# Turning x3 of six node-graph pairs with VectorE blocks and DRAM transfers instead of TensorE transposes

## The chip, the cores and the metric

The kernel runs on one Trainium2 chip. All 8 cores run the same program, each on its own eighth of the batch: 128 graphs in all, 16 graphs (8 pairs) on a core. The weights are copied to every core. Nothing is exchanged between the cores. The metric is the device time in microseconds (us) of the slowest core.

## The reference, cut to what is computed

Each of four layers is followed by a residual sum and a normalization over the 256 features. `x` is 128 graphs x 128 nodes x 256 features in float32, `adj` is 128 x 128 x 128.

```python
def _L0_gnn_ref(x, adj, W):
    deg = jnp.sum(adj, axis=-1, keepdims=True)
    agg = jnp.einsum('bij,bjf->bif', adj, x) / jnp.maximum(deg, EPS)
    return jax.nn.relu(jnp.einsum('bnf,of->bno', jnp.concatenate([x, agg], axis=2), W))
def _L1_gnn_ref(X, adj, mask, Wqk, Wv):
    q, k = jnp.split(X @ Wqk, 2, axis=-1)
    agg = jnp.einsum('bij,bjd->bid', adj, k * mask[:, :, None])
    w = inv_scale * mask * jnp.einsum('bid,bid->bi', q, agg)
    return jax.nn.softmax(w, axis=1)[:, :, None] * (X @ Wv)
def _L2_gnn_ref(x, adj, W1, b1, gamma, beta, W2, b2):
    h = layer_norm(jax.nn.relu(hypergraph_conv(x, adj, W1, b1)), gamma, beta)
    return hypergraph_conv(h, adj, W2, b2) + x
def _L3_gnn_ref(X, A, Wv, bv, aw, ab, Wk, bk):
    Xw = X @ Wv + bv
    e = leaky_relu((Xw @ aw[:d, 0])[:, None, :] + (Xw @ aw[d:, 0])[:, :, None] + ab[0], negative_slope=0.2)
    alpha_matrix = A * jnp.exp(e)
    transition = alpha_matrix / (jnp.sum(alpha_matrix, axis=-1, keepdims=True) + 1e-12)
    H, Xk = 0, X
    for k in range(3):
        H = H + Xk @ Wk[k] + bk[k]
        Xk = jnp.einsum('bij,bjd->bid', transition, Xk)
    return jax.nn.relu(H)
x = _layernorm(x + _L0_gnn_ref(x, adj, L0_gnn_W))                       # x1
x = _layernorm(x + _L1_gnn_ref(x, adj, nodemask, L1_gnn_Wqk, L1_gnn_Wv))  # x2
x = _layernorm(x + _L2_gnn_ref(x, adj, ...))                            # x3
x = _layernorm(x + _L3_gnn_ref(x, adj, ...))                            # the output
```

The inputs and the output are float32. The change touches the passage from x3 to the last layer: the matrix product `X @ Wk[k]` needs x3 with the features on the partitions, while x3 is made with the nodes there.

## The kernel before, in words

A core works through 8 **pairs** of graphs, numbered 0 to 7. A pair goes through some 90 **tasks**, each written as `name:pair`: `convolve:3` is the last matrix product of the third layer for pair 3. A task is one to six instructions of one engine, ends by raising a semaphore, and begins with waits on the semaphores of the tasks whose results it reads and of the last readers of the buffer that it overwrites.

Every engine has an order written out by hand: PE_ORDER, DVE_ORDER, ACT_ORDER, POOL_ORDER, and SP_ORDER for the DMA issues. An engine takes its tasks strictly in that order, so a task that waits holds up all that stand behind it. In PE_ORDER the number behind the @ is the PSUM bank; UNIT_SPLIT, UNIT_MIDDLE and the like name the buffer that each tile of each pair gets, in the order of use.

To keep float32 precision, a matrix that enters a product is split in a rounded part ("hi", made by ScalarE) and the rest ("lo", a subtraction); a product is then three matmuls (lines 722 to 724: hi hi, hi lo, lo hi).

The tasks around the change, for one pair, with their engine, line and what they do:

- `convolve` (PE, L722 to L724): 6 matmuls, the product of the third layer. `sum_x3` (DVE, L1367, two instructions): its result scaled, plus x2 twice. `stats_x3` (DVE, L1254, two), `moments_x3` (DVE, L1262, two), `root_x3` (POOL, L656 to L661, four): mean and 1/sqrt(variance). `make_x3` (ACT, L1050, two): x3, normalized, nodes on the partitions.
- `flip_x3` (PE, L742, four 128x128 transposes into a PSUM bank): x3 with the features on the partitions. `round_x3T` (ACT, L1040) makes hi out of the bank, `split_x3T` (DVE, L1239) makes lo from the bank and hi.
- `hop_two_a` and `hop_two_b` (PE, 6 matmuls each, one graph each): x3 times Wk[2] and the two score columns; they wait for `split_x3T`. `bias_scores` (DVE, L1375), `spread_scores` (PE, L942, two transposes), `sum_edges` and `exp_edges` (ACT, L1141 and L1147), `weigh_edges` (DVE, L1389, with the adjacency `adj_c` that `load_adj_c` fetches), `invert_rows` (DVE), `norm_rows` (ACT, L1153), `flip_edges` (PE, two transposes), `round_edgesT` (ACT), `split_edgesT` (DVE): the transition matrix.
- `round_xw2` (ACT, L1134), `split_xw2` (DVE): the hop-two product split. `hop_one` (PE, 18 matmuls), `round_hop`, `split_hop`, `hop_zero` (PE, 20 matmuls; for pair 7 cut in `zero_a` and `zero_b`), `sum_out`, `stats_out`, `moments_out`, `root_out`, `make_out`, `store`: the last layer's end.
- Of the third layer: `hidden_a`, `hidden_b` (PE, 6 matmuls each), `scale_b` (DVE), `relu_hidden` (ACT), `flip_h_a`, `flip_h_b` (PE, four transposes each), `project` (PE, 24 matmuls), `scale_projected` (DVE), `round_projected` (ACT), `split_projected` (POOL, L634).

The order that the change replaces reads like this on PE, in the stretch of x3 (lines 38 to 40):

```python
    flip_edges:1@7 flip_x3:2@3 convolve:6@6 hop_one:0@0 convolve:7@2 hop_two_a:2@4 flip_x3:3@1 flip_x3:4@5 hop_two_b:2@3
    hop_one:1@7 hop_two_a:3@6 spread_scores:2@0 hop_two_b:3@2 hop_two_b:4@1 hop_two_a:4@3 spread_scores:3@4 flip_x3:5@5
    flip_x3:6@0 flip_x3:7@7 hop_zero:0@2 spread_scores:4@6 flip_edges:2@4 hop_two_a:5@5 flip_edges:3@0 hop_two_a:6@1
```

Of the kernel before, what the change touches and what calls it, by code (L numbers as in the profile page):

```python
# [12 lines left out]
P = 128  # L13
# [14 lines left out]
    flip_x1:4@2 values:2@3 weigh:2@5 spread:1@1 aggregate:6@4 keys:3@0 keys:4@5 flip_x1:5@2 weigh:3@1 weigh:4@4 gather_w:1@0
    aggregate:7@5 keys:5@1 self:6@0 weigh:5@2 self:7@4 values:3@7 make_mean:0@5 spread:3@6 values:4@1 mix:0@0 values:5@2
    mix:1@4 hidden_a:0@6 hidden_b:0@5 hidden_b:1@0 flip_x1:6@4 gather_w:3@6 hidden_a:1@5 flip_h_b:0@6 keys:6@4 flip_x1:7@5  # L30
    values:6@6 flip_h_a:0@3 spread:5@4 weigh:6@0 flip_h_a:1@5 keys:7@4 values:7@0 weigh:7@7 gather_w:5@4 mix:2@3
    flip_h_b:1@5 project:0@4 spread:7@7 mix:3@1 hidden_b:2@2 hidden_a:2@3 hidden_a:3@7 convolve:0@4 hidden_b:3@5
    gather_w:7@1 flip_h_a:2@3 flip_h_b:2@2 mix:4@7 mix:5@4 project:1@1 hidden_b:4@6 hidden_a:4@0 hidden_a:5@7 flip_h_a:3@4
    hidden_b:5@1 convolve:1@3 project:2@5 flip_h_a:4@2 mix:6@0 flip_x3:0@6 mix:7@4 flip_h_b:3@3 flip_h_b:4@5 hidden_b:6@2
    convolve:2@0 hop_two_a:0@6 project:3@7 flip_h_a:5@1 flip_h_b:5@4 hidden_a:6@3 hidden_a:7@0 hop_two_b:0@5 convolve:3@7
    spread_scores:0@1 flip_h_b:6@4 flip_h_a:6@3 hidden_b:7@2 project:4@0 flip_h_a:7@4 flip_h_b:7@1 flip_edges:0@3
    flip_x3:1@2 project:5@5 hop_two_b:1@6 convolve:4@0 hop_two_a:1@3 project:6@4 spread_scores:1@2 project:7@1 convolve:5@5
    flip_edges:1@7 flip_x3:2@3 convolve:6@6 hop_one:0@0 convolve:7@2 hop_two_a:2@4 flip_x3:3@1 flip_x3:4@5 hop_two_b:2@3
    hop_one:1@7 hop_two_a:3@6 spread_scores:2@0 hop_two_b:3@2 hop_two_b:4@1 hop_two_a:4@3 spread_scores:3@4 flip_x3:5@5
    flip_x3:6@0 flip_x3:7@7 hop_zero:0@2 spread_scores:4@6 flip_edges:2@4 hop_two_a:5@5 flip_edges:3@0 hop_two_a:6@1  # L40
    hop_two_b:5@3 hop_two_b:6@6 hop_one:2@2 hop_one:3@4 flip_edges:4@0 hop_two_a:7@7 spread_scores:5@3 spread_scores:6@5
    hop_one:4@1 hop_two_b:7@6 hop_zero:1@2 spread_scores:7@0 flip_edges:5@3 flip_edges:6@5 hop_zero:2@6 hop_one:5@7
# [1461 lines left out]
```

## Time and profile before

| what | us |
|---|---|
| median of 3 runs (212.36 to 213.32) | 212.52 |
| the profiled execution, whole | 213.9 |
| its span on the slowest core (core 5), first to last instruction | 212.1 |
| spans of the eight cores | 209.4 to 212.1 |
| PE (TensorE matmul) busy | 199.6, 94% |
| DVE (VectorE) busy | 152.8, 72% |
| ACT (ScalarE) busy | 145.1, 68% |
| POOL (GpSimd) busy | 123.5, 58% |

The profile is one execution, taken on core 5. A matmul is shown from its start to its modelled end, and matmuls overlap, so what a matmul costs the engine is the distance from one start to the next, not its shown duration. Idle time of an engine that does not set the end costs nothing. "SPq" is the queue on which SyncE issues DMAs. All tiles of one size share a buffer in the kernel, so x3 appears under the name `units_middle`, and its split parts as `units_split`.

### The profile page before, as it was taken

Reading aid. Unit: us, or ns where it says so; the run is one execution under the profiler, and the core shown is the slowest. Engines: PE = TensorE matmul, PEld = TensorE weight load, DVE = VectorE, ACT = ScalarE, POOL = GpSimd, SP = SyncE. Lnnn points to the kernel's source line nnn. Section 1 sums busy time; section 2 is a strip of 40 time slices with the busy share of each in tenths; the row PEclk is TensorE's granted clock in tenths of the full one; section 3 lists DMA queues with packets and bytes.
Section 4 is the critical chain, followed back from the end, with each engine's and each line's share of the span. In section 5 each row is a group of like instructions: output and inputs, shape, how many; then the busy total and the mean of one; then the engine's idle time right before and its main releaser. Section 6 shows DMA issues by size and latency. Waiting matters only on the chain.

```text
span 212.1 us, 4755 instructions; the slowest of 8 cores (209.4 to 212.1 us)
## 1 busy us (share of the span) xinstructions
PE 199.6 (94%) x1536; PEld 192.2 (91%) x1536; DVE 152.8 (72%) x518; ACT 145.1 (68%) x330; POOL 123.5 (58%) x233
## 2 busy tenths in 40 slices
PE   4399999999999999999999999999999999999980
PEld 4299999999899997999898999899999999999980
DVE  1225688658539576999799999996997883695472
ACT  4448889998984587767647494983479886554332
POOL 3175989999899999365546546945384020031343
PEclk9959999999999999999999999999999999999996
DMA  5999876327320000000000000000000011002113
GB/s 119 257 244 336 223 216 169 105 59 258 112 72 5 0 2 3 0 0 3 2 0 5 0 0 0 5 25 5 11 14 3 25 53 51 28 3 99 49 53 148
DMA packets 10261, 14.62 MB, mean 69 GB/s; under 512 B 1398, under 2 KB 5884, under 8 KB 10236
## 3 DMA queue, kind: packets, MB, share of 16 engines
q1 hardware_dynamic: 10236, 14.31, 22.8%
q8 instruction: 13, 0.21, 0.4%
q14 instruction: 12, 0.10, 0.2%
HBM read 12.21 MB, written 2.10 MB: 67 GB/s over the span
## 4 chain that ended last, share of the span: by engine, by line
PE 91%; DMA 4%; DVE 1%; POOL 1%; issue 0%; SPq 0%; POOLq 0%; ACT 0%
PE bank L722 24%; PE bank L723 24%; PE bank L724 24%; DMA xT_in<-in_nodes_t 4%; PE bank L742 3%; PE bank L838 3%; PE bank L879 3%; PE bank L898 3%; PE bank L869 2%; PE bank L949 1%; PE bank L942 1%; PE bank L752 1%; PE bank L967 1%; PE bank L761 0%; PE bank L772 0%
## 5 line engine op out<-in xcount | busy, mean ns | idle before, releaser
L722 PE MATMUL bank<-w_hi,units_split 128*128 128x256 f32 (+1 forms) x160 | 51.4, 321 | 3.1 <-DVE units_split L1412 3.1
L723 PE MATMUL bank<-w_lo,units_split 128*128 128x256 f32 (+1 forms) x160 | 49.8, 311 | 0.0
L724 PE MATMUL bank<-w_hi,units_split 128*128 128x256 f32 (+1 forms) x160 | 49.8, 311 | 0.0
L1239 DVE TENSOR_TENSOR units_split<-bank,units_split 128x512 fp32r<-128x512 f32 x40 | 26.8, 682 | 12.4 <-ACT units_split L1040 9.8
L722 PEld LDWEIGHTS bank<-w_hi,units_split 128*128 128x128 f32 x160 | 31.4, 196 | 4.4 <-issue 3.3
L724 PEld LDWEIGHTS bank<-w_hi,units_split 128*128 128x128 f32 x160 | 31.3, 195 | 1.4
L723 PEld LDWEIGHTS bank<-w_lo,units_split 128*128 128x128 f32 x160 | 31.3, 196 | 1.1
L656 POOL TENSOR_TENSOR mean_minus<-moments,minus_one 128x2 f32<-128x2 f32 x31 | 6.1, 198 | 41.1 <-DVE moments L1262 41.0
L1050 ACT ACTIVATE units_middle<-units_middle,offset,rstd 128x256 f32<-128x256 f32 x48 | 26.1, 595 | 5.5 <-POOL offset L661 5.3
L1040 ACT ACTIVATE units_split<-bank 128x512 fp32r<-128x512 f32 x40 | 23.6, 599 | 8.6 <-PE bank L724 6.9
L658 POOL TENSOR_TENSOR rstd<-variance_eps,minus_half 128x2 f32<-128x2 f32 x39 | 27.1, 694 | 3.1
L1254 DVE BATCH_NORM_STATS2 stats<-units_middle 128x6 f32<-128x256 f32 x48 | 17.6, 412 | 2.0 <-POOL units_middle L682 1.8
L722 PE MATMUL bank<-units_split,units_split_half 128*128 128x256 f32 x64 | 18.5, 289 | 0.0
L722 PE MATMUL bank<-wk_hi,units_split 128*128 128x256 f32 x64 | 18.1, 283 | 0.0
L724 PE MATMUL bank<-wk_hi,units_split 128*128 128x256 f32 x64 | 18.1, 282 | 0.0
L723 PE MATMUL bank<-units_split,units_split_half 128*128 128x256 f32 x64 | 18.0, 282 | 0.0
L723 PE MATMUL bank<-wk_lo,units_split 128*128 128x256 f32 x64 | 18.0, 281 | 0.0
L724 PE MATMUL bank<-units_split,units_split_half 128*128 128x256 f32 x64 | 18.0, 281 | 0.0
L634 POOL TENSOR_TENSOR units_split<-units_middle,units_split 128x512 fp32r<-128x512 f32 x8 | 10.4, 1306 | 6.7 <-ACT units_split L1059 6.5
L1349 DVE SCALAR_TENSOR_TENSOR units_wide<-bank,dn_col,b_all 128x512 f32<-128x512 f32 x16 | 11.6, 742 | 2.0 <-PE bank L724 2.0
L1050 ACT ACTIVATE y_out<-y_out,offset,rstd 128x256 f32<-128x256 f32 x14 | 7.6, 597 | 7.8 <-POOL offset L661 7.8
L1126 ACT ACTIVATE units_split<-bank 128x512 fp32r<-128x512 f32 x16 | 9.0, 594 | 5.4 <-PE bank L898 5.3
(165 smaller groups left out, 613.5 us busy)
## 6 DMA issues: line engine op xcount, KB each, us to landing
xT_in<-in_nodes_t SPq DMA_DIRECT2D x8, 256.0 KB, 8.1
x_in<-in_nodes SPq DMA_DIRECT2D x8, 256.0 KB, 3.8
out<-y_out SPq DMA_DIRECT2D x7, 256.0 KB, 2.0
adjT_in<-in_nodes_t SPq DMA_DIRECT2D x8, 128.0 KB, 7.7
adj_in<-in_nodes_t SPq DMA_DIRECT2D x8, 128.0 KB, 6.2
masks_in<-in_nodes SPq DMA_DIRECT2D x8, 128.0 KB, 4.0
units_wide<-in_w SPq DMA_DIRECT2D x2, 512.0 KB, 4.0
adj_c<-in_nodes_t SPq DMA_DIRECT2D x8, 128.0 KB, 2.3
```

Of the source, the lines that this page charges most:

```text
L634: pool.tensor_tensor(flat(of(lo, t)), flat(of(full, t)), flat(of(hi, t)).bitcast(F32), ALU.subtract).then_inc(S[task], 1)
L658: last = pool.tensor_tensor(rstd[:, norm, t.pair], variance_eps[:, norm, t.pair], minus_half[:], ALU.pow)
L722: pe.matmul(dst, rows[0], columns[0], start=start, stop=False)
L723: pe.matmul(dst, rows[0], columns[1], start=False, stop=False)
L724: return pe.matmul(dst, rows[1], columns[0], start=False, stop=stop)
L742: last = pe.transpose(bank[:, at:at + P], src[:, b, c * P:(c + 1) * P], ident[:, :])
L1040: act.activation(as_row(of(dst, t)), bank_of(source, t)[:, 0:width], ACT.Copy)\
L1050: last = act.activation(x, x, ACT.Identity, bias=offset[:, norm, t.pair, b:b + 1], scale=rstd[:, norm, t.pair, b:b + 1])
L1126: act.activation(flat(of(hT_hi[b], t)), bank_of(source, t)[:, :], ACT.Copy).then_inc(S[task], 1)
L1239: dve.tensor_tensor(as_row(of(lo, t)), bank_of(source, t)[:, 0:width], as_row(of(hi, t)).bitcast(F32), ALU.subtract)\
L1254: last = dve.bn_stats(stats[:, norm, t.pair, b], of(NORMED[norm], t)[:, b])
L1349: dve.scalar_tensor_tensor(of(hidden, t)[:, b], bank_of(product, t)[:, :], dn_col[:, t.pair, b:b + 1], b1_all[:], ALU.mult, ALU.add).then_ ...
```

## The change

For pairs 1 to 6 x3 is no longer turned by TensorE. VectorE turns the whole tile of a pair, 128 partitions x 512 float32, within each 32x32 block (`block_x3`, one instruction). One DMA sends the result to a scratch area in DRAM (`send_x3`, 256 KB), and four DMAs fetch it back, each filling 32 partitions, with the blocks in their final place (`fetch_x3`; the pieces that lie together are 32 float32, 128 bytes, so one fetch DMA moves 512 pieces). `round_x3T` then reads the fetched tile in SBUF instead of a PSUM bank, and the rest, lo, is made by GpSimd (`lower_x3T`) instead of VectorE. Pairs 0 and 7 keep the TensorE way. The fetch of a pair waits in SyncE's queue until its own send has landed. The same code could do it for x1 (`BY_BLOCKS`), but its list is empty. `count` now takes every semaphore value from the written order.

All five orders and the buffer plans are written anew, those of the first layers too. The parts on which the argument rests:

```diff
 PE_ORDER, after:
+    flip_x3:0@6 hidden_a:6@7 hidden_a:7@1 convolve:2@4 project:3@2 flip_h_b:5@0 flip_h_b:6@6 flip_h_a:5@7 flip_h_a:6@3
+    hop_two_a:0@5 hop_two_b:0@4 project:4@1 project:5@0 convolve:3@7 convolve:4@3 spread_scores:0@2 hidden_b:7@4
+    hop_two_b:1@5 convolve:5@1 project:6@0 flip_edges:0@7 flip_h_b:7@2 flip_h_a:7@6 hop_two_b:2@4 hop_two_a:1@3 hop_one:0@0
+    spread_scores:1@7 convolve:6@2 hop_two_a:2@6 hop_zero:0@1 spread_scores:2@3 project:7@5 flip_edges:1@7 flip_edges:2@0
+    hop_two_a:3@2 hop_two_b:3@1 hop_one:1@3 hop_one:2@4 convolve:7@6 hop_two_b:4@5 spread_scores:3@7 hop_zero:1@0
+    hop_zero:2@1 flip_edges:3@2 hop_two_a:4@3 flip_x3:7@4 hop_two_b:5@6 spread_scores:4@7 hop_two_a:5@0 hop_one:3@1
 ACT_ORDER, after:
+    relu_hidden:7 norm_rows:0 round_x3T:2 make_x3:3 round_edgesT:0 round_h_b:7 round_h_a:7 round_projected:6 round_xw2:1
+    round_hop:0 sum_edges:1 exp_edges:1 make_x3:4 round_x3T:3 round_xw2:2 sum_edges:2 exp_edges:2 norm_rows:1 norm_rows:2
+    round_edgesT:1 round_edgesT:2 make_out:0 round_projected:7 round_xw2:3 make_x3:5 round_x3T:4 round_hop:1 make_x3:6
+    round_hop:2 sum_edges:3 exp_edges:3 norm_rows:3 round_x3T:5 make_x3:7 round_edgesT:3 round_x3T:6 round_x3T:7 round_xw2:4
 DVE_ORDER, after:
+    split_edgesT:2 bias_scores:3 split_xw2:3 block_x3:5 split_hop:1 block_x3:6 split_hop:2 sum_x3:7 stats_x3:7 weigh_edges:3
 POOL_ORDER, after:
+    split_projected:3 split_projected:4 split_projected:5 root_x3:3 lower_x3T:2 root_h:7 split_projected:6 root_x3:4
+    lower_x3T:3 root_out:0 root_x3:5 root_x3:6 split_projected:7 lower_x3T:4 root_x3:7 lower_x3T:5 root_out:1 lower_x3T:6
 SP_ORDER, after:
+    load_w2:0 load_bias:0 send_x3:1 fetch_x3:1 send_x3:2 fetch_x3:2 load_adj_c:2 send_x3:3 fetch_x3:3 load_adj_c:3 send_x3:4
+    load_adj_c:4 fetch_x3:4 store:0 send_x3:5 send_x3:6 fetch_x3:5 fetch_x3:6 load_adj_c:5 store:1 load_adj_c:6 load_adj_c:7
...
+BY_BLOCKS = dict(x1=(), x3=(1, 2, 3, 4, 5, 6))
...
+        blocks = dict(x1=unit("x1_blocks", [PAIR, FC, 4, 32]), x3=unit("x3_blocks", [PAIR, FC, 4, 32]))
+        turned = dict(x1=unit("x1T_turned", [PAIR, FC, N]), x3=unit("x3T_turned", [PAIR, FC, N]))
...
+            def send(name):
+                def go(t):
+                    sp.wait_ge(S["block_" + name], count("block_" + name, t.pair))
+                    there = scratch[name][BY_BLOCKS[name].index(t.pair)]
+                    sp.dma_start(there.rearrange("p b c k i -> p (b c k i)"), as_row(of(blocks[name], t)))\
+                        .then_inc(sent[name][BY_BLOCKS[name].index(t.pair) % 2], 16)
+                return go
+
+            def fetch(name):
+                def go(t):
+                    n = BY_BLOCKS[name].index(t.pair)
+                    free(sp, name + "T_turned", t)
+                    wait_sent(sp, name, t.pair)
+                    there = scratch[name][n]
+                    for k in range(4):
+                        sp.dma_start(of(turned[name], t)[32 * k:32 * k + 32].rearrange("j b c (a i) -> j (b c) a i", i=32),
+                                     there[:, :, :, k].rearrange("(a j) b c i -> j (b c) a i", a=4)).then_inc(fetched[name][n % 2], 16)
+                return go
...
+            def lower_turned(name, hi, lo):
+                def go(t):
+                    pool.wait_ge(S[f"round_{name}T"], count(f"round_{name}T", t.pair))
+                    pool.tensor_tensor(of(lo, t), of(turned[name], t).rearrange("p b c n -> p c b n"), of(hi, t).bitcast(F32), ALU.subtract)\
+                        .then_inc(S[f"lower_{name}T"], 1)
+                return go
...
+            def wait_split(name, t):
+                task = f"lower_{name}T" if t.pair in BY_BLOCKS[name] else f"split_{name}T"
+                pe.wait_ge(S[task], count(task, t.pair))
...
+            def turned_source(name, t):
+                if t.pair in BY_BLOCKS[name]:
+                    wait_fetched(act, name, t.pair)
+                    return of(turned[name], t).rearrange("p b c n -> p c b n")
+                act.wait_ge(S["flip_" + name], count("flip_" + name, t.pair))
+                return bank_of("flip_" + name, t)[:, :].rearrange("p (c b n) -> p c b n", c=FC, b=PAIR)
...
+            def block(name):
+                def go(t):
+                    dve.wait_ge(S["make_" + name], t.done())
+                    free(dve, name + "_blocks", t)
+                    dve.transpose(as_row(of(blocks[name], t)), flat(of(NORMED[{"x1": N_X1, "x3": N_X3}[name]], t)))\
+                        .then_inc(S["block_" + name], 1)
+                return go
```

## Rows read from the trace of the kernel before

**Rows 1.** The page: share of the span by engine (busy us, share, instructions).
```profile
PE 199.6 (94%) x1536; PEld 192.2 (91%) x1536; DVE 152.8 (72%) x518; ACT 145.1 (68%) x330; POOL 123.5 (58%) x233
```
**Rows 2.** Windows by stage: from:to, length, busy us per engine, PEclk, DMA share, GB/s.
```profile
10.60:16.30 5.70, 5.67 (x26) 5.70 (x27) 1.48 (x8) 2.81 (x9) 4.14 (x4) 0.50 0.99 250
16.30:100.00 83.70, 83.48 (x664) 80.49 (x662) 61.04 (x235) 68.06 (x156) 69.49 (x108) 1.00 0.33 97
100.00:150.00 50.00, 50.00 (x360) 46.50 (x359) 45.17 (x115) 32.57 (x64) 28.37 (x52) 1.00 0.01 4
150.00:205.00 55.00, 55.00 (x466) 54.72 (x466) 39.83 (x144) 35.10 (x90) 15.97 (x46) 1.00 0.11 37
```
**Rows 3.** The chain in time, flip_x3 of pairs 1 to 7: start, us, what.
```profile
141.88 0.44 PE bank L742 x4
154.24 0.44 PE bank L742 x4
158.97 0.94 PE bank L742 x8
166.08 1.31 PE bank L742 x12
```
**Rows 4.** Timeline of PE inside hop_one:5: start, duration, line.
```profile
187.30 0.29 PE L722 MATMUL bank<-wk_hi,units_split 128*128 128x256 f32 x1
187.42 0.28 PE L723 MATMUL bank<-wk_lo,units_split 128*128 128x256 f32 x1
```
**Rows 5.** Groups by line: count, busy us, mean ns of one, idle before and releaser.
```profile
L1239 DVE TENSOR_TENSOR units_split<-bank,units_split 128x512 fp32r<-128x512 f32 x40 | 26.8, 682 | 12.4 <-ACT units_split L1040 9.8 <-ACT units_middle L1074 2.2
L1040 ACT ACTIVATE units_split<-bank 128x512 fp32r<-128x512 f32 x40 | 23.6, 599 | 8.6 <-PE bank L724 6.9 <-PE bank L879 1.5
L634 POOL TENSOR_TENSOR units_split<-units_middle,units_split 128x512 fp32r<-128x512 f32 x8 | 10.4, 1306 | 6.7 <-ACT units_split L1059 6.5
L1389 DVE CUSTOM_DVE_ANT_0 units_narrow<-units_narrow,adj_c 128x128 f32<-128x128 f32 x16 | 4.1, 294 | 1.9 <-ACT units_narrow L1147 1.9
L1197 DVE TENSOR_TENSOR w_lo<-units_middle,w_hi 128x512 fp32r<-128x512 f32 x1 | 0.7, 693 | 4.6 <-ACT w_hi L999 4.6
L1212 DVE COPY beta_all<-bank 128x256 f32<-128x256 f32 x1 | 0.4, 402 | 0.0
```
**Rows 6.** Timeline of the x3 stage: start, duration, what; the last bracket is idle time.
```profile
160.66 1.09 ACT L1050 ACTIVATE units_middle<-units_middle,offset,rstd 128x256 f32<-128x256 f32 x2
160.75 0.23 DVE L1375 TENSOR_TENSOR scores<-bank,score_bias 128x2 f32<-128x2 f32 x2
160.90 0.24 DVE L1262 BATCH_NORM_AGGREGATE moments<-stats 128x2 f32<-128x6 f32 x2
161.21 0.20 POOL L656 TENSOR_TENSOR mean_minus<-moments,minus_one 128x2 f32<-128x2 f32 x1 [0.58 <-DVE moments L1262]
161.67 0.63 ACT L1134 ACTIVATE units_split<-bank 128x256 fp32r<-128x256 f32 x2
163.75 0.63 ACT L1141 ACTIVATE units_narrow<-bank,scores 128x128 f32<-128x128 f32 x2
165.35 0.42 ACT L1147 ACTIVATE units_narrow<-units_narrow 128x256 f32<-128x256 f32 x1
```
**Rows 7.** DMA issues: name, count, KB each, median us from issue to landing.
```profile
xT_in<-in_nodes_t SPq DMA_DIRECT2D x8, 256.0 KB, 8.1
out<-y_out SPq DMA_DIRECT2D x7, 256.0 KB, 2.0
adj_c<-in_nodes_t SPq DMA_DIRECT2D x8, 128.0 KB, 2.3
```
**Rows 8.** Issue times on SyncE's queue of adj_c, ns min/median/max.
```profile
L539 SPq DMA_DIRECT2D adj_c<-in_nodes_t x8: 327/328/1027, 56.5 to 180.9; - x8
```
**Rows 9.** Windows around one adj_c load and around one store; columns as in Rows 2.
```profile
166.60:169.60 3.00, 3.00 (x28) 3.00 (x27) 2.48 (x13) 2.66 (x9) 0.00 (x0) 1.00 0.13 44
193.60:196.60 3.00, 3.00 (x28) 3.00 (x27) 1.70 (x5) 0.12 (x2) 0.34 (x2) 1.00 0.23 87
```

More of the change, by code:

```diff
@@ L28 @@
[L28 to L42, printed above, removed]
@@ new lines @@
+    spread_scores:1@7 convolve:6@2 hop_two_a:2@6 hop_zero:0@1 spread_scores:2@3 project:7@5 flip_edges:1@7 flip_edges:2@0
+    hop_two_a:3@2 hop_two_b:3@1 hop_one:1@3 hop_one:2@4 convolve:7@6 hop_two_b:4@5 spread_scores:3@7 hop_zero:1@0
+    hop_zero:2@1 flip_edges:3@2 hop_two_a:4@3 flip_x3:7@4 hop_two_b:5@6 spread_scores:4@7 hop_two_a:5@0 hop_one:3@1
+    spread_scores:5@2 hop_two_a:6@4 hop_two_a:7@7 hop_two_b:6@3 flip_edges:4@5 hop_two_b:7@0 flip_edges:5@6
+    spread_scores:6@2 hop_zero:3@1 spread_scores:7@5 hop_one:4@2 hop_one:5@3 flip_edges:6@4 flip_edges:7@6 hop_zero:4@0
@@ L97 @@
-    relu_hidden:6 double_x2:6 double_x2:7 round_h_b:6 round_h_a:6 sum_edges:0 round_xw2:0 exp_edges:0 relu_hidden:7
-    norm_rows:0 round_h_a:7 round_h_b:7 round_edgesT:0 round_x3T:1 round_projected:4 round_projected:5 round_xw2:1
-    sum_edges:1 exp_edges:1 round_projected:6 norm_rows:1 round_projected:7 round_x3T:2 round_edgesT:1 make_x3:3 round_hop:0
-    make_x3:4 make_x3:5 round_x3T:3 make_x3:6 round_xw2:2 round_x3T:4 make_x3:7 sum_edges:2 round_hop:1 round_xw2:3
-    exp_edges:2 sum_edges:3 round_x3T:5 round_x3T:6 norm_rows:2 exp_edges:3 round_xw2:4 norm_rows:3 sum_edges:4
@@ L450, in graph_layers @@
         zeroed = sem("zeroed")
+        sent, fetched = ({name: [sem(f"{name}_{what}{i}") for i in range(2)] for name in BY_BLOCKS if BY_BLOCKS[name]} for what in ("sent", "fetched"))
+        scratch = {name: nc.dram_tensor(f"{name}_turned", [max(1, len(pairs)), P, PAIR, FC, 4, 32], F32, kind="Internal").ap()
+                   for name, pairs in BY_BLOCKS.items()}
         def by_slot(name, buffer):
@@ L560, in _ @@
                 load_xT=load_xT, load_adjT=load_adjT, load_adj=load_adj, load_x=load_x, load_masks=load_masks, load_adj_c=load_adj_c,
+                send_x1=send("x1"), send_x3=send("x3"), fetch_x1=fetch("x1"), fetch_x3=fetch("x3"),
                 store=store, store_a=store_graph(0, "store_a", "make_a"), store_b=store_graph(1, "store_b", "make_b"),
@@ L832, in weigh @@
                 bank = take(t, "weigh")
[L833 to L834 removed]
+                pe.wait_ge(S["copy_keys"], count("copy_keys", t.pair))
+                if t.pair in BY_BLOCKS["x1"]:
+                    wait_fetched(pe, "x1", t.pair)
+                    whole = of(turned["x1"], t).rearrange("p b c n -> p c b n")
+                else:
+                    pe.wait_ge(S["copy_x1T"], count("copy_x1T", t.pair))
+                    whole = of(x1T, t)
                 for b in range(PAIR):
                     for c in range(FC):
[L838 removed]
+                        last = pe.matmul(bank[:, b * N:(b + 1) * N], of(keysT, t)[:, c, b], whole[:, c, b],
                                          start=c == 0, stop=c == FC - 1)
@@ L1071, in copy_x1T @@
             def copy_x1T(t):
-                act.wait_ge(S["flip_x1"], t.done())
+                act.wait_ge(S["flip_x1"], count("flip_x1", t.pair))
                 free(act, "x1T_whole", t)
@@ L1288, in reduce_w @@
                 dve.wait_ge(S["weigh"], t.done())
-                dve.wait_ge(S["mask_adj"], t.done())
+                dve.wait_ge(S["mask_adj"], count("mask_adj", t.pair))
                 for b in range(PAIR):
```

259 lines of the change are left out of this document (140 added, 119 removed).

## The prediction

> **What bounds the kernel now.** I read the page's shares first. TensorE (PE) is busy for 94% of the span, VectorE (DVE) for 72%, the others for less [rows 1]. A share is an average over stages, so the windows come next: PE is busy for 83.48 of 83.70 us, 50.00 of 50.00 and 55.00 of 55.00 in the three stretches from 16.3 to 205.0 us, at the full clock (2.4 GHz, PEclk 1.00); only from 10.6 to 16.3 us is the granted clock 0.50, its lower level of 1.2 GHz [rows 2]. So there is no gap on PE to close: the time falls only if PE gets less to do, and it rises by whatever PE is newly made to wait. What an engine needs in its own stretch is the second thing to see: DVE is busy for 45.17 of the 50 us from 100 to 150, so it has little to give there, while GpSimd (POOL) has 15.97 of 55.00 us after 150, and the DMA engines are almost idle from 100 on, at shares of 0.01 and 0.11 [rows 2].
>
> **What is removed.** The chain in time shows what a flip costs PE: four transposes take 0.44 us, two flips together 0.94, three 1.31 [rows 3]. Six flips, those of pairs 1 to 6, are 0.44 + 0.44 + 0.94 + 2/3 of 1.31 = 2.69 us; at 0.44 each they are 2.64. I take **2.6 us off PE**. All other PE work stays, in another order. DVE loses six subtractions of 0.68 us (L1239), 4.1 us [rows 5].
>
> **What is added to the engines.** A block transpose of 128 x 512 float32 is not in this trace. From above I bound it by 1.39 us, twice a two-operand subtraction of the same shape in SBUF, 0.69 us (L1197); from below by 0.40 us, a copy of half the columns (L1212) [rows 5]. I take 0.69, as that row has the shape and the memory: six are 4.1 us, so DVE comes out even (from -1.7 to +4.2 us). `round_x3T` reads SBUF instead of a PSUM bank; I leave it at 0.60 us (L1040). `lower_x3T` is a subtraction on POOL with the shape of L634, 1.31 us [rows 5]: six are 7.9 us, in stretches where POOL is less than 60% busy [rows 2]; they cost nothing as throughput, but each stands in POOL's order ahead of later `root` tasks and in the path of its own pair.
>
> **What is added as waiting.** SyncE gets six sends and 24 fetch DMAs. A send is a store of 256 KB like `out`, 2.0 us from issue to landing; an issue takes 0.33 us [rows 7, 8]. The fetch is the unknown: four DMAs with 512 pieces of 128 bytes each, where no transfer of the trace can be read with so many pieces. One `adj_c` load has 128 pieces (one per partition) of 1024 bytes, one store 128 of 2048 bytes. The windows give 0.13 x 3 us x 16 engines / 128 = 49 ns per piece and 0.23 x 3 x 16 / 128 = 86 ns [rows 9]. A line through both is 12 ns and 37 ns per KB, so 17 ns for 128 bytes (an estimate): a fetch DMA occupies the engines for 512 x 17 / 16 = 0.54 us, against 0.39 for `adj_c`. The last of four issues starts 3 x 0.33 = 1.0 us after the first, `adj_c` lands 2.3 us after its issue [rows 7, 8], and the data is later by 0.15 + 3 x (0.54 - 0.33) = 0.8. Together **4.1 us** from the first issue to the landing. Lower end: 1.0 + 2.3 = 3.3. Upper end: each like `xT_in` in the crowded start, 8.1 [rows 7], so 9.1. I take 4.1, since the queues are empty here as they are around `adj_c`.
>
> **What hides it.** In the new order each fetch lies beside PE work of other pairs. I compare, for the tightest places, the chain with the PE work written between its two ends: 0.12 us per 256-column matmul [rows 4], 0.11 per transpose [rows 3], 0.07 us per hand-over between engines (161.14 to 161.21, [rows 6]).
>
> Pair 5. The chain starts at the end of `hop_two_b:3`, because ACT has to make `round_xw2:3` before `make_x3:5`, and ends at `hop_two_b:5`: `bias_scores:3` 0.23, `round_xw2:3` 0.63, `make_x3:5` 1.09, `round_x3T:4` 0.60, `round_hop:1` 0.60, `make_x3:6` 1.09, `block_x3:6` 0.69, the issue of `send_x3:6` 0.33 (it stands ahead of `fetch_x3:5`), the fetch 4.1, `round_x3T:5` 0.60, `lower_x3T:5` 1.31 [rows 5, 6, 8]. That is 11.3, plus seven hand-overs 0.5 and the last matmul's tail of 0.28 - 0.12 = 0.2 [rows 4]: 12.0. PE has between them `hop_one:1` and `:2` (36 matmuls), `convolve:7`, `hop_two_b:4` and `hop_two_a:4` (18), `hop_zero:1` and `:2` (40) and 8 transposes: 94 x 0.12 + 0.9 = 12.2. **Margin 0.2 us.**
>
> Pair 4. On SyncE `fetch_x3:4` stands behind `load_adj_c:4`, which waits for `weigh_edges:2`. From the end of `spread_scores:2`: 0.63, 0.42 and 2 x 0.29 for the edges, 0.33 for the issue, 4.1, with five hand-overs and the tail 6.6 us until it lands [rows 5, 6, 8]. ACT reaches `round_x3T:4` 2.3 us after `hop_two_b:3`, which PE ends 36 x 0.12 + 0.4 = 4.7 us after `spread_scores:2`: at 7.0. The margin is 0.4, and what it lacks goes into pair 5's chain a second time, as `make_x3:6` stands behind `round_x3T:4`. Pair 4's own product has 9.8 us of PE work to hide 8.6, a margin of 1.2. Counted in the same way, pair 2 has 0.6 us (from `hidden_b:7`, over `relu_hidden:7` and `norm_rows:0`, which ACT does before `round_x3T:2`), pairs 1, 3 and 6 over 1.5.
>
> So with a fetch of F us pair 5 stalls PE by about (F - 4.3) + (F - 4.5), each where positive: nothing at 4.1, 1.2 at 5.0, 2.6 at 5.7, 4.2 at 6.5.
>
> **The rest of the new orders** reshuffles the first layers too. It removes no PE work there, and the loads that PE waits for first are issued in the same order, so no gain; a loss cannot be bounded from the trace of before, except that PE's gaps there are now 0.22 us in 83.70 [rows 2]. For this, and for four chains with margins of a few tenths, I add 0.4 us.
>
> **The sum.** 2.6 off, 0.4 back: -2.2 us. The profiled execution took 213.9 us, its span 212.1, with 1.8 around it: 211.7 and 209.9 after. It lies 1.4 above the median of the runs, 212.5; from the median the forecast is **210.3 us**.
>
> **The rivals.** (1) The fetch is longer than its cover; this one ends on the other side. Place: `round_x3T:5` on ACT and behind it `lower_x3T:5` on POOL, then `hop_two_b:5`. It decides from F = 5.7, where the stall is the 2.6 us that were saved. At F = 6.5 the time is 212.5 - 2.6 + 4.2 = 214.1; at the upper end of 9.1, 219.3. For it: 2048 pieces in one fetch, sixteen times a load's number, and margins of 0.2 and 0.4. Against it: 17 ns per piece on the line of two sizes, and idle DMA engines [rows 2, 9]. A stall near 3 us might also bring the lower clock, as in the stretch from 10.6 [rows 2]; that is not in the price. The Trainium skill (VectorE: DVE Perf Modes, "The three transpose paths") warns that a plain DMA that transposes by strides is 19 times slower than a crossbar transpose; here the strides run over pieces of 32 elements, since VectorE has done the turn inside, and no row here shows such a copy. By that warning this rival is the outcome.
>
> (2) A fetch between 5.2 and 6.2: most of the gain goes back, 211.5 to 213.5, no change that can be told.
>
> (3) The block transpose is at its upper end: 6 x 0.7 = 4.2 us more on DVE, in the stage where it is busiest, and 0.7 in pair 5's chain. The nearest margins would let some 1.5 us through: 211.8.
>
> **Chances.** About 0.5%, or 1.1 us, is what a measurement of this kernel can tell from no change. Forecast (209.6 to 211.4) 0.53; rival 1 beyond that bound 0.23; rival 2 0.14; rival 3 0.10, one fifth of it still faster. Faster 0.55, same 0.22, slower 0.23. The range leaves out the long end of rival 1: 209.6, with no loss at all and a little more than 2.6 saved, to 214.5, F = 6.7.
>
> **What would show it.** Right: L742 falls from 64 transposes to 40 and PE's busy time by about 2.6 us; the windows from 100 to the end show PE busy throughout; a fetch lands about 4 us after its first issue; ACT's idle time ahead of `round_x3T` has DMA as its releaser, but PE's has no POOL. Wrong: PE waits at `hop_two` for POOL's `lower_x3T`, by the sum above; SyncE's issues of the fetch last longer than 0.33 us; the block transpose is far from 0.69 us; PE gaps before 100 us, where the change only reorders; the granted clock falls after 16.3 us.

## The result and the profile after

The changed kernel takes 215.05 us against 212.95 beside it: a ratio of 1.0099 with a 95% interval of 1.0066 to 1.0133, so **1.0% slower**. The 215.05 is the median of nine of 11 executions; in the other two the cores of one die showed a lower granted clock (0.85 to 0.86) and took 229.5 and 231.3 us, and with them the median is 215.15. The forecast was 210.3, its range ended at 214.5. The profiled execution took 213.0 us, the shortest of all, while the profiled one of before took 213.9, longer than any of its 11 runs: the two profiles show where PE waits, not how large the loss is. The slowest core here is core 4 with a span of 211.2 us, the others had 207.1 to 211.1.

The page's shares and chain, beside [rows 1] and the chain of before (there PE had 91% of it):

```profile
PE 196.1 (93%) x1512; PEld 188.7 (89%) x1512; DVE 152.0 (72%) x518; ACT 146.3 (69%) x330; POOL 130.8 (62%) x239
...
PE 62%; DMA 12%; POOL 8%; SPq 5%; ACT 4%; issue 3%; DVE 3%; POOLq 0%; ACTq 0%; DVEq 0%
```

PE lost its 24 transposes and yet sets only 62% of the chain. The stages (columns as in [rows 2]) show where it waits:

```profile
16.30:100.00 83.70, 83.10 (x660) 80.34 (x659) 61.56 (x229) 65.53 (x152) 69.68 (x112) 1.00 0.34 97
100.00:150.00 50.00, 49.09 (x357) 45.84 (x357) 45.18 (x118) 34.66 (x65) 31.40 (x54) 1.00 0.12 31
150.00:205.00 55.00, 52.27 (x433) 51.31 (x432) 37.86 (x141) 34.17 (x88) 19.80 (x48) 1.00 0.28 70
```

PE is no longer busy throughout behind 100 us; the clock stays at its higher level of 2.4 GHz (PEclk 1.00), so no step of the clock is in this. The groups of the new operations and their waits (columns as in [rows 5]; L1363 is the block transpose, L1129 `round_x3T` from SBUF, L686 `lower_x3T`, L779 here `hop_two`), and SyncE's issues (ns min/median/max; L586 the fetch, L575 the send):

```profile
L779 PE MATMUL bank<-w_two_hi,units_split 128*128 128x258 f32 x32 | 9.8, 306 | 1.3 <-POOL units_split L686 1.3
...
L686 POOL TENSOR_TENSOR units_split<-units_middle,units_split 128x512 fp32r<-128x512 f32 x6 | 7.7, 1284 | 11.3 <-ACT units_split L1129 11.3
...
L1363 DVE STREAM_TRANSPOSE units_middle<-units_middle 128x512 f32<-128x512 f32 x6 | 4.3, 710 | 2.2 <-ACT units_middle L1112 2.1
...
L1129 ACT ACTIVATE units_split<-units_middle 128x512 fp32r<-128x512 f32 x6 | 3.8, 630 | 8.0 <-DMA units_middle<-x_turned 8.0
```

```profile
L586 SPq DMA_DIRECT2D units_middle<-x_turned x24: 568/637/684, 124.4 to 172.9; - x24
L575 SPq DMA_DIRECT2D x_turned<-units_middle x6: 320/332/359, 122.2 to 167.7; - x6
```

Block transpose, subtraction, rounding and send cost what the prediction gave them. The fetch doesn't: 0.57 to 0.68 us per issue where I had 0.33. ScalarE waits 8.0 us for fetches, and PE for GpSimd's `lower_x3T`, which is what I had written would show me wrong. The chain in time (start, us, what) shows that it is not one fetch:

```profile
139.12 0.79 DVE units_middle L1452 x2
139.93 0.57 SPq L586
140.55 0.63 SPq L586
141.22 0.64 SPq L586
141.90 3.52 DMA units_middle<-x_turned
...
149.31 1.31 POOL units_split L680
150.63 0.57 SPq L586
...
152.61 3.17 DMA units_middle<-x_turned
...
156.34 0.64 ACT units_split L1211 x2
156.98 0.53 ACT units_narrow L1218 x2
157.53 0.43 ACT units_narrow L1224
158.09 0.29 DVE units_narrow L1474
158.39 0.20 DVE units_narrow L1474
158.63 0.33 SPq L565
159.05 0.57 SPq L586
...
161.02 3.82 DMA units_middle<-x_turned
...
166.37 0.60 ACT units_middle L1112
166.99 0.72 DVE units_middle L1363
167.73 0.32 SPq L575
168.15 0.57 SPq L586
...
170.16 3.67 DMA units_middle<-x_turned
...
174.39 1.08 ACT units_middle L1112 x2
...
175.61 0.63 PE bank L799 x4
```

From 139.9 to 175.6 us the end is set by **the fetches of pairs 2, 3, 4 and 5 one behind the other**, each 5.1 to 5.8 us from its first issue to its landing (141.90 + 3.52 - 139.93 = 5.5 for pair 2). What links them is ScalarE's order and SyncE's: behind the rounding that waits for fetch 3 stand `round_xw2:2` and the edges (L1211, L1218, L1224), behind them `weigh_edges:2` (L1474), `load_adj_c:4` (L565) and fetch 4. Two links I had not priced: fetch 2 starts as `sum_x3:3` (L1452) ends, fetch 3 as `split_projected:6` (L680) ends, because these free the buffers that the fetches fill; their sends had landed 0.7 to 0.9 us earlier. On PE the waits stand ahead of `hop_two_b:2` (0.6 to 2.2 us per core), `flip_edges:2` (up to 0.9), `hop_two_b:4` (0.4 to 0.8) and `flip_x3:7` (0.8 to 2.0).

Two measures serve for all runs. **F** is the time of one fetch, from its first issue to its last landing, over six pairs and eight cores. PE's **excess** is the time from the start of each PE task to the start of the next, less the time that this kind of task takes where nothing holds it (`project` 2.87, `hop_one` 2.14, ...), summed; given is the mean of the eight cores. It is not zero where nothing waits noticeably, so only its differences count.

| kernel | time | ratio to before | F, median (range) | excess, 17 to 100 us | excess, behind 100 us |
|---|---|---|---|---|---|
| before | 212.95 | 1 | - | 5.6 | 4.1 |
| changed | 215.05 | 1.010 | 5.24 (4.5 to 6.5) | 4.5 | 7.9 |
| e1, plain fetch | 208.70 | 0.982 | 2.7 | 4.1 | 3.3 |
| e2, four plain | 209.27 | 0.983 | 3.5 | 4.1 | 3.3 |
| e3, 512-byte pieces | 209.20 | 0.984 | 3.6 | 4.2 | 3.5 |
| e10, plain, begun late | 215.60 | 1.011 | 5.3 | 4.2 | 9.4 |
| e8, plain, later still | 222.36 | 1.045 | 6.6 | 4.5 | 16.3 |
| e9, flips, new orders | 211.63 | 0.994 | - | 4.2 | 4.4 |

Times are medians. The kernel before was measured anew beside each group of runs (212.7 to 213.4 us), so a difference between kernels is taken from the ratios and given as a share of 212.95 us. F and the excess are of one execution each: the same fetch had a median of 5.0, 4.9 and 4.8 us in the profiles of e6, e7 and e11, which leave the four transfers as they are.

### The profile page after: what moved, and what is told of

Read it like the earlier page. It is cut to its first block, busy times and chain, and to the rows that moved or that the text cites. A ratio compares the mean times of both kernels' runs of the same rounds, so it can differ in the third digit from the quotient of the medians.

```text
span 211.2 us, 4749 instructions; the slowest of 8 cores (207.1 to 211.2 us)
## 1 busy us (share of the span) xinstructions
PE 196.1 (93%) x1512; PEld 188.7 (89%) x1512; DVE 152.0 (72%) x518; ACT 146.3 (69%) x330; POOL 130.8 (62%) x239
## 4 chain that ended last, share of the span: by engine, by line
PE 62%; DMA 12%; POOL 8%; SPq 5%; ACT 4%; issue 3%; DVE 3%; POOLq 0%; ACTq 0%; DVEq 0%
PE bank L779 16%; PE bank L781 16%; PE bank L780 16%; DMA units_middle<-x_turned 7%; PE bank L941 4%; SPq L586 4%; DMA x_in<-in_nodes 3%; PE bank L960 3%; DMA xT_in<-in_nodes_t 3%; PE bank L900 3%; ACT units_middle L1112 2%; PE bank L799 1%; POOL units_middle L735 1%; POOL wk_lo L648 1%; POOL w_lo L648 1%
## 5 line engine op out<-in xcount | busy, mean ns | idle before, releaser
L779 PE MATMUL bank<-w_hi,units_split 128*128 128x256 f32 (+1 forms) x160 | 51.6, 322 | 1.3 <-DVE units_split L1497 1.3
L780 PE MATMUL bank<-w_lo,units_split 128*128 128x256 f32 (+1 forms) x160 | 49.3, 308 | 0.0
L779 PEld LDWEIGHTS bank<-w_hi,units_split 128*128 128x128 f32 x160 | 30.9, 193 | 2.5 <-issue 1.4
L781 PEld LDWEIGHTS bank<-w_hi,units_split 128*128 128x128 f32 x160 | 30.8, 192 | 1.5
L1316 DVE TENSOR_TENSOR units_split<-bank,units_split 128x512 fp32r<-128x512 f32 x34 | 22.9, 683 | 12.5 <-ACT units_split L1102 9.6
L1102 ACT ACTIVATE units_split<-bank 128x512 fp32r<-128x512 f32 x24 | 14.3, 594 | 6.3 <-PE bank L781 4.5
L779 PE MATMUL bank<-units_split,units_split_half 128*128 128x256 f32 x64 | 18.4, 288 | 0.0
L779 PE MATMUL bank<-wk_hi,units_split 128*128 128x256 f32 x64 | 18.2, 285 | 0.0
L686 POOL TENSOR_TENSOR units_split<-units_middle,units_split 128x512 fp32r<-128x512 f32 x6 | 7.7, 1284 | 11.3 <-ACT units_split L1129 11.3
L680 POOL TENSOR_TENSOR units_split<-units_middle,units_split 128x512 fp32r<-128x512 f32 x8 | 10.3, 1292 | 6.3 <-ACT units_split L1136 6.3
```

Source lines behind the costliest of these rows:

```text
L680: pool.tensor_tensor(flat(of(lo, t)), flat(of(full, t)), flat(of(hi, t)).bitcast(F32), ALU.subtract).then_inc(S[task], 1)
L779: pe.matmul(dst, rows[0], columns[0], start=start, stop=False)
L780: pe.matmul(dst, rows[0], columns[1], start=False, stop=False)
L781: return pe.matmul(dst, rows[1], columns[0], start=False, stop=stop)
L1102: act.activation(as_row(of(dst, t)), bank_of(source, t)[:, 0:width], ACT.Copy)\
L1316: dve.tensor_tensor(as_row(of(lo, t)), bank_of(source, t)[:, 0:width], as_row(of(hi, t)).bitcast(F32), ALU.subtract)\
```

## The experiments

My theory after the profile: the fetch is longer than its cover. Rivals: the new orders or the added work cost by themselves; short pieces crowd the DMA engines.

**e1: a plain fetch.**

```diff
-                    for k in range(4):
-                        sp.dma_start(of(turned[name], t)[32 * k:32 * k + 32].rearrange("j b c (a i) -> j (b c) a i", i=32),
-                                     there[:, :, :, k].rearrange("(a j) b c i -> j (b c) a i", a=4)).then_inc(...)
+                    sp.dma_start(as_row(of(turned[name], t)), there.rearrange("p b c k i -> p (b c k i)")).then_inc(...)
```

> The changed kernel with the fetch of a pair as one transfer of 128 pieces of 2048 bytes, row to row, in place of four transfers of 512 pieces of 128 bytes; what it leaves out is the moving of the 32x32 blocks to their place. All orders, the block transpose, the send and GpSimd's subtraction stay. Theory (the fetch of 5.2 to 5.8 us is not covered, and its waiting is what costs): one issue of 0.33 us and a landing of 2.0 as the send has, so 2.3 us in all, under every margin; the waits at hop_two_b:2, hop_two_b:4 and flip_x3:7 go, PE's gaps in the last 100 us fall from some 3 us to under 0.5 on each core, and the time is 210.3 to 211.2. Rival (the new orders or the added work on VectorE and GpSimd cost, whatever the fetch takes): the time stays at 214 or more, with the gaps where they are.

Measured 208.70 us, ratio 0.982 (0.980 to 0.985): all waits at these places are gone, the excess behind 100 us is 3.1 to 3.4 on every core, and the time is lower than either theory had it. Against a plain fetch the one of the changed kernel costs 1.0099 - 0.982 = 2.8%, 5.9 us. An issue takes 0.33 us:

```profile
L585 SPq DMA_DIRECT2D units_middle<-x_turned x6: 319/336/377, 124.5 to 166.3; - x6
```

**e2: four plain transfers**, each `as_row(of(turned[name], t))[32 * k:32 * k + 32]` from 32 rows of the scratch.

> As the one before, but with four transfers of 32 rows, 32 pieces of 2048 bytes each; it too leaves out the moving of the blocks. It parts the number of transfers from the number of pieces. Theory of the pieces (an issue lasts 0.57 to 0.68 us because of 512 pieces): issues of 0.33 us or less, the last of them landing some 2.2 us later, so the fetch takes about 3.3 us and the time is 210.3 to 211.3. Rival of the transfers (an issue lasts longer because four follow each other on SyncE's queue): issues stay at 0.6, the fetch takes 4.4 us or more, and the time is 211.5 to 213.5.

Measured 209.27 us, ratio 0.983 (0.981 to 0.986), F 3.5; again faster than expected. The issues lie between the two, 0.34 us for the first of four and 0.42 for the others:

```profile
L586 SPq DMA_DIRECT2D units_middle<-x_turned x24: 309/421/425, 124.8 to 168.1; - x24
```

So the number of transfers takes a part (0.42 against 0.33), and the pieces, or the pattern with more dimensions that goes with them, the rest (0.64).

**e3: pieces of 512 bytes.** VectorE reads the blocks in the order in which one partition will need them, so that four land side by side:

```diff
-                    dve.transpose(as_row(of(blocks[name], t)), flat(of(NORMED[...], t)))
+                    dve.transpose(as_row(of(blocks[name], t)), of(NORMED[...], t).rearrange("p b (c k i) -> p k (b c) i", k=4, i=32))
...
+                        sp.dma_start(of(turned[name], t)[32 * k:32 * k + 32].rearrange("j a b c i -> j a (b c i)"),
+                                     there[:, k].rearrange("(a j) b c i -> j a (b c i)", a=4)).then_inc(...)
```

> The whole computation. VectorE reads x3 in another order of its 32-column blocks, so that the four blocks that go to one partition lie side by side: the fetch has four transfers of 128 pieces of 512 bytes, a quarter of the pieces. ScalarE and GpSimd read the fetched tile in runs of 32. Theory of the pieces: issues of about 0.33 us, a landing of 2.3 to 2.5, so 3.3 to 3.6 us for the fetch; PE's waits for lower_x3T go nearly all, and the time is 210.5 to 211.5, faster than both kernels. Rival of the transfers: issues of 0.6 and a fetch of 4.5 or more, 212 to 214. Rival of the strides: the block transpose with three dimensions takes longer than 0.71 us, or the rounding more than 0.63, and gives part of it back.

Measured **209.2 us, ratio 0.984 (0.981 to 0.987)**: the whole computation, faster than both kernels by 1.6% and more, and below the range expected. Its fetch issues and its strided operations:

```profile
L587 SPq DMA_DIRECT2D units_middle<-x_turned x24: 303/429/449, 125.1 to 169.1; - x24
```

```profile
L687 POOL TENSOR_TENSOR units_split<-units_middle,units_split 128x512 fp32r<-128x512 f32 x6 | 7.7, 1286 | 4.1 <-ACT units_split L1134 3.9
...
L1368 DVE STREAM_TRANSPOSE units_middle<-units_middle 128x512 f32<-128x512 f32 x6 | 4.3, 712 | 1.2 <-ACT units_middle L1114 1.2
...
L1134 ACT ACTIVATE units_split<-units_middle 128x512 fp32r<-128x512 f32 x6 | 3.8, 625 | 0.8 <-DMA units_middle<-x_turned 0.7
```

The strides cost nothing (712, 625 and 1286 ns against 710, 630 and 1284), and ScalarE's wait for fetches falls from 8.0 to 0.7 us. A quarter of the pieces brings F from 5.2 to 3.6 us, 0.1 above pieces of 2048 bytes. Of the 1.6 us the issues are about 0.6, as the last of the four starts 1.4 us after the first and not 2.0; the landing of the last is the other 1.0 (2.2 us and not 3.2). On a DMA engine a piece of 128 bytes took 13 ns, one of 512 bytes 27, one of 2048 84 (medians), so 10, 19 and 24 bytes per ns. The Trainium skill (DMA: Bandwidth & Descriptors, "Specifications") names 512 bytes as the least transfer for the full rate. By that rule nothing is gained beyond: the two values of F agree with it, the times on the engines don't quite.

**e4 and e5: the flips put back in the new orders**, with `BY_BLOCKS = dict(x1=(), x3=())`, to part the orders from the blocks.

> The changed kernel's new orders with the old way for all eight pairs: flip_x3 of pairs 1 to 6 put back into PE's order shortly ahead of where round_x3T stands on ScalarE, split_x3T back into VectorE's, and no blocks, sends, fetches or lower_x3T. It parts the orders from the blocks. Theory (the fetch costs, the orders nothing): PE's work is back at that of before, and the time is 212.5 to 213.5. Rival (the orders cost by themselves): 214 or more, with gaps on PE in the first layers. If the new orders alone are better than the old, it is under 212.3.

> Again the new orders with flip_x3 of all pairs on PE, but with each flip right behind the end of its make_x3, some 3 us ahead of its rounding for most pairs (in the run before it stood 0.8 us ahead, so that rounding and split_x3T could not be done by hop_two), and with the PSUM banks of that stretch dealt out anew so that no flip waits for a bank. Theory (the new orders are better by themselves, by 1 to 2 us in the stretch from 17 to 100 us and nearly 1 us behind it, and the flips cost 2.1 to 2.6): 208.7 + 2.4 = 211.1, between 210.6 and 211.8, faster than before. Rival (the new orders are no better and need the blocks to be any good): 212.7 or more, with waits on PE at hop_two_b:2, flip_edges:2, hop_two_b:4 and flip_x3:7 as in the run before.

Measured 215.14 (ratio 1.012, 1.009 to 1.015) and 214.88 us (1.011, 1.008 to 1.014): on the face of it the rival. But the excess behind 100 us is 7.5 and 7.1, the same on each core to 0.2 us, where that of the fetch differs by 3: PE waited at places that my own placing made. In e4 each flip stood too near its `hop_two`; in e5 `round_x3T:1` and `:3` waited on ScalarE for late flips, and `bias_scores:4` stood behind `split_x3T:6`. Neither run answers the question; e9 repeats it with the flips placed by e5's timeline:

```diff
 PE_ORDER (each flip ahead of the task that it precedes here; banks dealt out again):
+    flip_x3:1 hidden_a:6 ... flip_x3:2 spread_scores:0 ... flip_x3:3 hop_one:0 ... flip_x3:4 hop_one:1 ... flip_x3:5 convolve:7 ... flip_x3:6 hop_zero:1
 DVE_ORDER, against e5:
-    split_x3T:6 bias_scores:4
+    bias_scores:4 split_x3T:6
```

> The new orders with all eight flips on PE once more. In the run before (214.9) PE waited 3.3 us on every core at four places that my own placing made: flip_x3:1 and :3 stood late on PE, so that ScalarE's round_x3T and all behind it waited, and split_x3T:6 stood ahead of bias_scores:4 on VectorE. Now each flip of pairs 1 to 6 stands 1 to 3 us or more ahead of its rounding, split_x3T:6 behind bias_scores:4, and the banks are dealt out again. Theory (the new orders by themselves save 1 to 2 us between 17 and 100 us and nearly 1 us behind, the flips cost 2.1 to 2.6): 208.7 + 2.4 = 211.1, between 210.6 and 212.0. Rival (without the blocks the new orders are no better than the old): 212.5 or more, with PE's excess between 17 and 100 us above the 4.0 us that all runs with the new orders had.

Measured 211.63 us, ratio 0.994 (0.991 to 0.997). **The new orders by themselves, with the flips so placed, are 0.6%, 1.3 us, faster.** The stretch from 16.3 us on in e9 (slowest core, columns as in [rows 2]) has PE busy for the whole of 83.70 us:

```profile
16.30:100.00 83.70, 83.70 (x666) 81.09 (x665) 61.56 (x233) 66.88 (x154) 70.21 (x110) 1.00 0.35 95
```

The excess says more than that row, since the modelled ends of matmuls hide gaps of a tenth: 4.2 us there against 5.6 before; the gaps that went stood behind `weigh:1`, `values:2`, `keys:2` and `weigh:2`. This gain does not hang on where the flips stand, as the excess of that stretch is 4.0 in e4 and e5 too.

**e8 and e10: a long fetch without short pieces.** The plain fetch of e1, with six and then four small transfers ahead of it:

```diff
+                    for k in range(6):    # 4 in e10
+                        sp.dma_start(spare[n, k], there[0:32, 0, 0, 0:2].rearrange("p k i -> p (k i)")).then_inc(spared, 16)
                     sp.dma_start(as_row(of(turned[name], t)), ...)
```

> The plain fetch of the first run (one transfer of 128 pieces of 2048 bytes, without the moving of the blocks to their place), with six small transfers of 8 KB from DRAM to DRAM issued ahead of it by the same queue, which nobody reads: at 0.42 us each the fetch starts 2.5 us later, so 5.2 us from the first issue to the landing, as long as in the changed kernel, without a short piece. It parts the length of the fetch from the number of its pieces. Theory (only the length counts): the waits come back at the same places, PE's excess behind 100 us is 3 to 4 us over that of the first run, and the time is 212.0 to 215.0. Rival (the short pieces crowd the DMA engines, and slow other loads and stores by that): 208.5 to 210.

> The plain fetch (128 pieces of 2048 bytes, without the moving of the blocks to their place) with four small transfers ahead of it in place of six. In the run with six each took 0.61 us of SyncE's queue and the fetch was 6.6 us long, more than I wanted; with four it is 5.1, the length that it has in the changed kernel (median 5.2). Theory (only the length counts, whatever the pieces): PE waits ahead of hop_two_b:2, flip_edges:2, hop_two_b:4 and flip_x3:7 as in the changed kernel, PE's excess behind 100 us is 7 to 9 us against 3.3 in the first run, and the time is 212.5 to 215. Rival (it takes short pieces to make the loss): 208.5 to 210.5.

Measured 222.36 us (ratio 1.045, 1.043 to 1.047) at F = 6.6, and 215.60 us (1.011, 1.007 to 1.014) at F = 5.3. Both lie above the ranges of the theory; in e8 a small transfer held the queue for 0.58 us and not 0.42, so that the fetch came out longer than meant. **e10 has the fetch length of the changed kernel, no piece under 256 bytes, and its time.** So the length alone is enough for the loss, and no cost of short pieces beyond it shows. The trace of the changed kernel agrees: at 13 ns for a piece of 128 bytes a fetch transfer occupies the DMA engines for 512 x 13 / 16 = 0.42 us (an estimate), less than the 0.64 us that its issue takes. e10's SyncE queue (start, us) around fetch 2, and its PE's waits (us in total, times, longest; L782 from L689 is `hop_two` behind `lower_x3T`, L802 the flips, of which `flip_x3:7` behind `make_x3:7` is the longest):

```profile
138.55 0.33 SPq L578 DMA_DIRECT2D x_turned<-units_middle  x1
141.46 2.34 SPq L589 DMA_DIRECT2D spare<-x_turned  x4
143.84 0.57 SPq L590 DMA_DIRECT2D units_middle<-x_turned  x1
```

```profile
PE bank L782 <- POOL units_split L689: 2.3, 2, 1.7
PE bank L802 <- ACT units_middle L1115: 2.0, 2, 1.4
```

From 3.6 to 5.2 us of F the time rises by 5.5 us (e3 to the changed kernel), from 5.3 to 6.6 by 7.3 (e10 to e8): more than 5 us per us once the cover is used up. The chain of several fetches above is what I put this down to.

**e6: fetch 5 ahead of send 6** (`send_x3:5 fetch_x3:5 send_x3:6 fetch_x3:6` on SyncE).

> The changed kernel with one swap on SyncE's queue: fetch_x3:5 ahead of send_x3:6, which waits for block_x3:6 and so for make_x3:6. Fetch 5 can then start when its own send has landed, some 1.6 us earlier. Theory (pair 5's chain over make_x3:6, block_x3:6 and send_x3:6 is what PE waits for at flip_x3:7, 0.6 to 1.7 us per core): most of that wait goes, 213.6 to 214.5. Rival (something else is late there by as much, as lower_x3T:4 on GpSimd or round_x3T:4): no change, 214.8 to 215.5. Fetch 6 starts 0.4 us later, for which there is cover.

Measured 216.25 us (ratio 1.014, 1.008 to 1.019), no better, and above both ranges. The wait left `flip_x3:7` (0.8 to 2.0 us per core, then none) and came back a little later at `spread_scores:5` (1.3 to 2.1 us on cores 4 to 7). PE's waits there and SyncE's queue, both of core 4 (L1004 is `spread_scores`, L1460 `bias_scores`):

```profile
PE bank L1004 <- DVE scores L1460: 1.2, 1, 1.2
```

```profile
166.02 0.33 SPq L575 DMA_DIRECT2D x_turned<-units_middle  x1
168.34 2.61 SPq L586 DMA_DIRECT2D units_middle<-x_turned  x4
170.99 0.62 SPq L575 DMA_DIRECT2D x_turned<-units_middle  x1
173.56 2.60 SPq L586 DMA_DIRECT2D units_middle<-x_turned  x4
```

Send 6 now stands behind 2.6 us of fetch issues, and `bias_scores:5` stands on VectorE behind `split_x3T:7`, whose rounding stands on ScalarE behind that of fetch 6.

The issue time is a resource of its own: what is won for one pair is taken from the next. My "there is cover" for fetch 6 was wrong.

**e7: make_x3:7 ahead of round_x3T:5** on ScalarE.

> The changed kernel with one swap on ScalarE: make_x3:7 ahead of round_x3T:5. ScalarE is idle there until fetch 5 lands, so make_x3:7 lies in idle time. Theory (the place is round_x3T:5, lower_x3T:5, hop_two_b:5, as I had put it; flip_x3:7 only shows the wait because it stands first on PE): flip_x3:7 no longer waits, hop_two_b:5 waits in its place for lower_x3T:5, 1.3 us behind round_x3T:5, and the time stays within 0.5 us, 214.6 to 215.6. Rival (make_x3:7, 1.1 us on ScalarE behind the rounding, is the cause): the wait goes, 213.5 to 214.5.

Measured 214.33 us (ratio 1.007, 1.004 to 1.010), not told apart from the changed kernel; taken alone, the time would lie in the rival's range. The waits decide for the theory: `flip_x3:7` no longer waits, and `hop_two_b:5` waits 1.0 to 1.8 us in its place (PE's waits for L686 rise from 1.3 to 4.0 us on the slowest cores). The place is the one that the prediction named.

```profile
PE bank L779 <- POOL units_split L686: 4.0, 3, 2.2
```

**e11 and e12: nothing issued right behind fetches 2 and 4** (`load_adj_c:2` behind `send_x3:3`, `store:0` behind `send_x3:5`), on the changed kernel and on e3.

> The changed kernel with two moves on SyncE's queue: load_adj_c:2 behind send_x3:3 and store:0 behind send_x3:5, so that no load and no store is issued right behind fetches 2 and 4. In the changed kernel these two are the longest fetches (5.0 to 6.5 us for pair 2, 5.6 to 6.0 for pair 4, the others mostly 4.5 to 5.3). Theory (the transfer issued behind them shares the DMA engines with their last pieces): fetches 2 and 4 shorten by 0.5 to 1.0 us, PE's wait ahead of hop_two_b:2 (0.6 to 2.2 us) and hop_two_b:4 shrink by as much, and the time is 213.2 to 214.4. Rival (they are long by themselves, from what the other cores move at that time): fetches and time unchanged, 214.8 to 216.

> The same two moves on the version with pieces of 512 bytes (209.2 us), where fetch 2 took 4.6 us on two cores and 3.3 to 3.7 on the others, and PE waited 0.2 to 0.4 us ahead of hop_two_b:2 on those two. Theory: fetch 2 stays at 3.3 to 3.7 us on every core and the time is 208.6 to 209.2. Rival (nothing was left to gain): 209.0 to 209.6. A loss would mean that adj_c:2 or out:0 is now late itself.

Measured 214.84 us (ratio 1.011, 1.007 to 1.016) and 208.95 us (0.982, 0.976 to 0.987), both within the spread of the kernels that they start from. Fetches 2 and 4 stayed at 4.8 to 6.1 and 5.2 to 6.0 us in e11, fetch 2 at 3.3 to 4.2 us in e12, whose two expected ranges lie too near each other for its time to decide. Why these two are the longest is open.

## Why the prediction failed

- **2.6 us off PE.** Right within the noise: 24 transposes fewer; e9 to e1, which differ by the blocks with no wait, is 0.994 to 0.982, 1.2% or 2.6 us, with each ratio known to 0.3%. Counted from start to start, the six flips take 2.2 us in e9; some of the rest is that e9 waits more (an excess of 4.4 behind 100 us, against 3.3). PE's busy time fell by 3.5 us (199.6 to 196.1), more than forecast; with its modelled ends it is a loose measure.
- **Block transpose 0.69, `lower_x3T` 1.31, rounding 0.60, send 2.0 us.** Right: 0.71, 1.28, 0.63 and 2.0 to 2.1. Rival 3 is out.
- **Fetch 4.1 us: the step that failed.** F was 5.24. The term that failed is the issues: "the last of four issues starts 3 x 0.33 = 1.0 us after the first" took 0.33 from a load of 128 pieces; it was 2.0 (141.90 - 139.93). I had scaled the time on the DMA engines by the pieces, and not the time on SyncE's queue. The other term, 3.1 us from the last issue to the landing, came out (3.2 in the median, 2.5 to 4.6), but in part by luck: 0.6 of it was to be a backlog of transfers issued faster (every 0.33 us) than the engines move them (0.54). They were issued every 0.64 us and occupied the engines for 0.42, so there was no such backlog, and without it my working gives 2.5. What makes the landing longer than that is open.
- **The margins, the second failure, and the larger one.** The point where pair 2 begins to stall was near: 0.6 over 4.1 makes 4.7; on every core PE waited ahead of `hop_two_b:2` for F - 4.34 us (5.49 gave 1.15, 6.13 gave 1.79, 6.52 gave 2.18). But I took the margins one by one and only pair 5's as doubled. At F = 5.24 my formula gives 0.94 + 0.74 = 1.7 us, so that even with the right F I would have forecast 212.5 - 2.6 + 1.7 = 211.6, a gain; the runs give 5.9 us. I had not followed what stands behind a waiting rounding on ScalarE into the next pair's edges, `adj_c` load and fetch, nor the buffers that a fetch waits for. So the fetches of four pairs came to stand in series, where I had counted those of pairs 4 and 5 alone.
- **No gain from the new orders, 0.4 us for a loss.** Wrong in sign: 1.3 us gained (e9). PE's row of 83.48 in 83.70 us [rows 2] looked like no gap to close, but a busy matmul is modelled to its end, which hid waits of 0.8 us on that core and 1.4 in the mean of eight.
- **Rival 1** is what happened, with its sign and with its place (e7) as one of four; the longest wait, 2.2 us, is ahead of `hop_two_b:2`. Its point of decision, F = 5.7, was too late: by the runs, before's 212.95 is reached between 3.6 and 5.2 us. Its price at 6.5, 214.1, was 222.4 at 6.6 (e8). Rival 2 had the length right, 5.2 to 6.2, and with it 211.5 to 213.5: too low by the same margins. The warning from the Trainium skill (VectorE: DVE Perf Modes, "The three transpose paths") pointed the right way; its factor of 19 is against another transfer, which no run here has. Against a send of the same 256 KB the fetch takes 5.2 over 2.1 us, 2.5 times.

The sum, by ratios of one median: 212.95, less 1.3 for the orders (e9), less 2.6 for the flips (e1), is 209.1; 5.9 us of waiting for fetches make it 215.05. Not every core loses this much. Over the nine executions a core's span is 210.3 us in the mean and 213.3 on the slowest; before, beside the experiments, these were 209.3 to 209.7 and 210.9 to 211.6. Some 0.6 to 1.0 us of the loss is in the mean core, the rest is that the cores drew apart, and the slowest counts.

## What to carry to other kernels

When a transfer with many short pieces is to be hidden, cost its issues on the queue by a transfer with as many pieces, and follow what stands behind each waiting instruction into the next round: margins of one round are not independent, and past them a us cost more than five here. Shape the data so that pieces grow before moving the transfer about; here reordering a read on VectorE for nothing saved 5.5 us on the changed kernel, while the moves on SyncE's queue (e6, e11) saved nothing that could be told. And a bound engine's busy time of 99.7% can hide more than a per cent of waits: count from start to start.

## What I had not expected of the hardware

- The time that SyncE spends on an issue depends on what is issued and on what went before: 0.33 us alone, 0.42 to 0.43 as the second to fourth of four with 32 or 128 pieces, 0.57 for the first and 0.64 for the others of four with 512 pieces, 0.62 for an `adj_c` load right behind such a fetch, 0.58 for transfers of 8 KB from DRAM to DRAM, and 0.57 for the plain fetch right behind these (e10) against 0.33 alone (e1). What rule is behind it these runs don't tell.
- A VectorE block transpose of 128 x 512 float32 takes 0.71 us, and as long when it reads its blocks in another order.
- The cores drew apart: in the changed kernel F ranged from 4.5 to 6.5 us over pairs and cores, the spans from 207.1 to 211.2; before, the spans had 209.4 to 212.1. In e4 and e5, which have no fetch, the excess behind 100 us is the same on each core to 0.2 us.
